# Gamma on two weight matrices: from GpSimd, in transposed layout, to ScalarE, in stored layout with transposing returns

### What is the reference?

```python
xn = _layernorm(x)                                  # x: 2 x 8192 x 1024
x + attn(xn) + ffn(xn)

def attn(x):                                        # 16 heads of 64
    q, k, v = split(_rmsnorm(x, scale1) @ qkv_w.T)
    q, k = phi(q), phi(k)                           # phi(t) = exp(-0.5 t^2)
    kv = einsum('bhnd,bhne->bhde', k, v)
    z = 1 / (einsum('bhnd,bhd->bhn', q, k.sum(2)) + 1e-6)
    out = einsum('bhnd,bhde,bhn->bhne', q, kv, z)
    x = x + gamma * (out @ proj_w.T + proj_b)
    hdd = gelu(_rmsnorm(x, scale2) @ conv1_w.T + conv1_b)
    return x + gamma * (hdd @ conv2_w.T + conv2_b)

def ffn(x):                                         # fp4 by blocks of 16 before each product
    h = silu(fp4(x) @ fp4(w_gate).T) * (fp4(x) @ fp4(w_up).T)
    return fp4(h) @ fp4(w_down).T
```

### What was edited?

Gamma scales the columns of the transposed weights, that is the rows of the stored ones. So the weights are now handed over untransposed, and ScalarE multiplies each row (one per partition) by its own gamma. The 8 tiles of the projection and the 16 of the second convolution are jobs of the slots, one in each key/value step from the 22nd on; their results go to DRAM and come back by transposing transfers. GpSimd's two multiplications and the loads for the second are gone, and the rule for a second job in a key/value step looks at the last two jobs and not at the last one.

```diff
-    folds = [('w', kc) for kc in range(8)] + [('p', r) for r in range(8)]
+    folds = [('w', kc) for kc in range(8)]
+    gammas = [('p', r) for r in range(8)] + [('c', r) for r in range(16)]
...
-    pool = {'g': 3.2, 'u': 3.2, 'd': 3.2, 'p': 3.6, 'w': 0.6}
+    pool = {'g': 3.2, 'u': 3.2, 'd': 3.2, 'p': 1.2, 'w': 0.6, 'c': 1.2}
...
-            if kind == 'kv' and k in dve and items and items[-1].beat == b:
+            if kind == 'kv' and k in dve and any(
+                    it.beat == b and it.kind in dve for it in items[-2:]):
                 break
...
+        if kind == 'kv' and a > T_all // 3 and gammas:
+            items.append(Item(*gammas.pop(0), b))
+            cp -= 0.6
...
-    for k in [2, 4] + [3] * 4 + [2] * 7:
+    for k in [2, 4, 4, 3, 3]:
...
+        def pj_load(j):
+            for r in range(8):
+                it = item_of['p', r]
+                sp.wait_ge(L_st[it.slot], it.store)
+            sp.wait_ge(P_k, 2 * T_all)
+            engine.dma_start(pj[j][:], d_pjf[:, j * 128:(j + 1) * 128],
+                             transpose=True).then_inc(L_pj, 16)
+
+        def c2_load(m):
+            for r in range(16):
+                it = item_of['c', r]
+                sp.wait_ge(L_st[it.slot], it.store)
+            sp.wait_ge(P_pj, 2 * T_own)
+            for k in range(6):
+                sp.wait_ge(L_oa[k], xo_all[k])
+            engine.dma_start(c2[m][:], d_c2f[:, m * 128:(m + 1) * 128],
+                             transpose=True).then_inc(L_c2, 16)
...
-                for kc in range(8):
-                    engine.dma_start(pj[kc][:], d_pjf[kc * 128:(kc + 1) * 128, :]
-                                     ).then_inc(L_pj, 16)
                 for t in range(4):
                     xo_load(t)
+                for j in range(8):
+                    pj_load(j)
...
+            if 0 < b - first_beat['unit'] < 5:
+                for m in range(4):
+                    c2_load(4 * (b - first_beat['unit'] - 1) + m)
...
+            else:
+                g = it.r if it.kind == 'p' else it.r // 2
+                ac.wait_ge(L_job[sl], it.load)
+                ac.wait_ge(L_const[4], 16)
+                if it.before:
+                    ac.wait_ge(L_st[sl], it.before)
+                engine.activation(out[sl][:], val[sl][:], AF.Copy, scale=gcol[:, g:g + 1]
+                                  ).then_inc(A_fold, 1)
...
-            elif it.kind == 'p':
-                gp.wait_ge(L_job[sl], it.load)
-                gp.wait_ge(L_const[4], 16)
-                if it.before:
-                    gp.wait_ge(L_st[sl], it.before)
-                engine.tensor_tensor(out[sl][:], val[sl][:], gam[:], ALU.mult
-                                     ).then_inc(G_out, 1)
-                gp.wait_ge(G_out, it.pool)
...
-        def c2_fold(f):
-            gp.wait_ge(P_pj, 2 * T_own)
-            for k in range(6):
-                gp.wait_ge(L_oa[k], xo_all[k])
-            gp.wait_ge(L_cw[fold_st[f]], 16 * fold_use[f])
-            engine.tensor_tensor(c2[f - 16][:], cst[fold_st[f]][:], gam[:], ALU.mult
-                                 ).then_inc(G_c2, 1)
...
-                pe.wait_ge(G_c2, 16)
+                pe.wait_ge(L_c2, 256)
```

More of the change, by code:

```diff
@@ L147, in make_plan @@
             room -= 1
+        if kind == 'kv' and a > T_all // 3 and gammas:
+            items.append(Item(*gammas.pop(0), b))
+            cp -= 0.6
         cd = min(cd, 8.0)
         cp = min(cp, 10.0)
-    assert not jobs, jobs
+    assert not jobs and not gammas, jobs
     return beats, items
@@ L171, in build_nc @@
     d_gamma = din('gamma', [1, C])
+    d_gcol = din('gamma_c', [128, 8])
     d_pb = din('proj_b', [1, C])
@@ L174, in build_nc @@
     d_qkvT = din('qkv_wT', [C, 3 * C])
-    d_projT = din('proj_wT', [C, C])
+    d_proj = din('proj_w', [C, C])
     d_c1T = din('conv1_wT', [C, HID])
-    d_c2T = din('conv2_wT', [HID, C])
+    d_c2 = din('conv2_w', [C, HID])
     d_wg = din('w_gate', [IFF, C])
@@ L194, in build_nc @@
     d_pjf = dtmp('pjf', [C, C], BF16)
+    d_c2f = dtmp('c2f', [C, HID], BF16)
     beats, items = make_plan(T_all, T_own)
@@ L229, in build_nc @@
             it.q = n_quant
-        if it.kind in 'gudxhp':
+        if it.quant:
             n_pool += 1
             it.pool = n_pool
-        if it.kind == 'w':
+        if it.kind in 'wpc':
             n_fold += 1
@@ L248, in build_nc @@
     hitem = {a: item_of['h', a] for a in unit_order}
[L252 to L256, removed]
+    fold_st = [f % 6 for f in range(16)]
+    fold_last = [max(f for f in range(16) if fold_st[f] == k) for k in range(6)]
     fold_loads, fold_ops = {}, {}
     f, b = 0, first_beat['unit']
-    for k in [2, 4] + [3] * 4 + [2] * 7:
+    for k in [2, 4, 4, 3, 3]:
         if f == 0:
@@ L267, in build_nc @@
         f += k
-    assert f == 32, f
+    assert f == 16, f
     xo_buf = [(t if t < 10 else t - 6) % 4 if t < 10 or t >= 12 else t - 6
@@ L287, in build_nc @@
     L_xn = sems('l_xn1_', 4)
-    L_const = sems('l_const', 5)
+    L_const = sems('l_const', 6)
     L_id = sem('l_ident')
@@ L299, in build_nc @@
     L_cw = sems('l_cw', 6)
+    L_c2 = sem('l_c2')
     L_x2T = sem('l_x2T')
@@ L355, in build_nc @@
     G_xo = sem('g_xo')
-    G_c2 = sem('g_c2')
     P_tr = sem('p_tr')
@@ L393, in build_nc @@
     c1bc = lin('c1bsb', [128, 16], F32)
-    gam = lin('gamsb', [128, C], F32)
+    gcol = lin('gcol', [128, 8], F32)
     ones1 = lin('ones1sb', [1, 128], BF16)
@@ L439, in build_nc @@
     rowt = at('rowt', [1, C], F32, A0 + 40 * KB)
+    grow = at('grow', [1, C], F32, A0 + 23 * KB)
     ident = at('ident', [128, 128], BF16, A0 + 44 * KB)
@@ L612, in cw_load @@
             k = fold_st[f]
[L613 to L618, removed]
+            if f >= 6:
+                sp.wait_ge(A_c1, f - 5)
             if k == 0:
@@ L628, in cw_load @@
                 sp.wait_ge(G_xo, T_own)
[L629 to L633, removed]
+            engine.dma_start(cst[k][:], d_c1T[(f // 2) * 128:(f // 2 + 1) * 128,
+                                              (f % 2) * C:(f % 2 + 1) * C]
+                             ).then_inc(L_cw[k], 16)
+        def pj_load(j):
[14 more added lines that the diff above has]
+                             transpose=True).then_inc(L_c2, 16)
         engine.dma_start(ident[:], d_ident[:]).then_inc(L_id, 16)
@@ L744, in own_norm @@
             prev = it.prev
-            if prev.kind == 'w':
+            if not prev.quant:
                 ac.wait_ge(A_fold, prev.fold)
@@ L764, in c1_fold @@
                 ac.wait_ge(L_oa[k], xo_all[k])
-            ac.wait_ge(L_cw[fold_st[f]], 16 * fold_use[f])
+            ac.wait_ge(L_cw[fold_st[f]], 16 * (f // 6 + 1))
             ac.wait_ge(L_const[1], 16)
@@ L949, in scalar_program @@
                         ac.wait_ge(G_xo, T_own)
[L950 to L954, removed]
+                        ac.wait_ge(A_c1, fold_last[m // 4] + 1)
                     ac.wait_ge(L_const[2], 16)
@@ L967, in scalar_program @@
             for f in fold_ops.get(b, []):
-                if f < 16:
-                    c1_fold(f)
+                c1_fold(f)
             if b:
@@ L1160, in src_of @@
             if it.kind == 'p':
-                return d_projT[rows, :]
+                return d_proj[rows, :]
+            if it.kind == 'c':
+                return d_c2[it.r // 2 * 128:(it.r // 2 + 1) * 128,
+                            it.r % 2 * C:(it.r % 2 + 1) * C]
             if it.kind == 'g':
@@ L1174, in dst_of @@
                             ].rearrange("(i p) c -> p i c", p=128)
+            if it.kind == 'c':
+                return d_c2f[it.r // 2 * 128:(it.r // 2 + 1) * 128,
+                             it.r % 2 * C:(it.r % 2 + 1) * C]
             rows = slice(it.r * 128, (it.r + 1) * 128)
@@ L1246, in oat_load @@
                 gp.wait_ge(A_c1, 16)
-                gp.wait_ge(G_c2, 16)
             engine.dma_start(oat[t % 2][:], d_oa[t * 128:(t + 1) * 128, :]
@@ L1275, in gpsimd_program @@
             load(it)
-        engine.dma_start(gam[:], d_gamma.partition_broadcast(128)).then_inc(L_const[4], 16)
+        engine.dma_start(gcol[:], d_gcol[:]).then_inc(L_const[4], 16)
+        engine.dma_start(grow[:], d_gamma[:]).then_inc(L_const[5], 16)
         for n, (d_b, dst) in enumerate(((d_pb, gpb), (d_c2b, gc2b))):
@@ L1281, in gpsimd_program @@
             gp.wait_ge(L_row, 16 * (n + 1))
-            gp.wait_ge(L_const[4], 16)
-            engine.tensor_tensor(dst[:], rowt[:], gam[0:1, :], ALU.mult).then_inc(G_row, 1)
+            gp.wait_ge(L_const[5], 16)
+            engine.tensor_tensor(dst[:], rowt[:], grow[:], ALU.mult).then_inc(G_row, 1)
         for b, (kind, a) in enumerate(beats):
@@ L1302, in gpsimd_program @@
                 oat_store(T_own - 1)
-            for f in fold_ops.get(b, []):
-                if f >= 16:
-                    c2_fold(f)
             for it in by_round[b]:
@@ L1559 @@
         'c1bc': col(L0_attn_conv1_b),
```

(6 more changed lines are left out.)

### Where does the old version spend its time?

The page is one execution under the profiler, slowest core; times in us unless marked ns, Lnnn a source line. Parts: engine busy times, 40 slices in busy tenths (PEclk is TensorE's granted clock), DMA queues, the critical chain, the costliest instruction groups (busy, mean ns, idle before and its releaser), DMA issues.

```text
span 1475.3 us, 20701 instructions; the slowest of 8 cores (1464.7 to 1475.3 us)
## 1 busy us (share of the span) xinstructions
PE 1342.7 (91%) x6496; PEld 611.6 (41%) x6496; DVE 1054.7 (71%) x1256; ACT 689.0 (47%) x1017; POOL 543.6 (37%) x474
## 2 busy tenths in 40 slices
PE   2799999888899999888778879999999999999998
PEld 1344444433444444333233334444444456444443
DVE  3588888788999993798469999899798966111111
ACT  4477768555688867666272433235324522300000
POOL 3324343555433341467626563444343332100000
PEclk9999999999999999999989989999999999999999
DMA  9698889878654339589982635534434169895981
GB/s 280 202 241 216 253 241 189 235 205 205 194 140 132 85 97 250 132 211 236 237 274 90 155 107 135 153 93 108 108 115 121 51 118 190 175 190 138 185 176 72
DMA packets 273867, 248.39 MB, mean 168 GB/s; under 512 B 224848, under 2 KB 224864, under 8 KB 273760
## 3 DMA queue, kind: packets, MB, share of 16 engines
q1 hardware_dynamic: 234768, 113.85, 37.5%
q0 software_dynamic: 30928, 108.05, 23.0%
q10 hardware_dynamic: 8064, 25.17, 5.9%
HBM read 129.56 MB, written 64.49 MB: 132 GB/s over the span
## 4 chain that ended last, share of the span: by engine, by line
PE 44%; DVE 18%; DMA 15%; issue 12%; ACT 4%; POOL 3%; SPq 2%; DVEq 0%; ACTq 0%; POOLq 0%
PE ps L1470 15%; PE ps L1517 8%; PE ps L1499 8%; PE ps L1488 5%; DVE val L1034 5%; DMA val<-w_gate 4%; DVE scl L1019 4%; DMA xn2d<-xn 3%; PE ps L1317 3%; DMA val<-w_up 3%; PE ps L1350 2%; DVE scl L1022 2%; SPq L607 2%; DVE bnb L985 2%; POOL out L1186 2%
## 5 line engine op out<-in xcount | busy, mean ns | idle before, releaser
L1317 PE MATMUL ps<-w,xT 128*128 128x512 bf16 x2048 | 468.1, 386 | 42.6 <-ACT vext L790 21.9
L1186 POOL TENSOR_TENSOR out<-val,scl 128x1024 bf16<-128x1024 f32 x126 | 246.0, 1952 | 520.5 <-DVE val L1037 520.3
L1470 PE MATMUL ps<-rg,xqT 128*128 128x512 bf16 (+1 forms) x1536 | 316.4, 366 | 31.3 <-DVE val L1130 29.6
L1317 PEld LDWEIGHTS ps<-w,xT 128*128 128x128 bf16 x2048 | 199.3, 99 | 283.7 <-issue 69.1
L1470 PEld LDWEIGHTS ps<-rg,xqT 128*128 128x128 bf16 x1536 | 150.1, 99 | 193.2 <-issue 47.7
L1027 DVE TENSOR_TENSOR val<-val,inv 128x1024 f32<-128x1024 f32 x126 | 186.4, 1480 | 13.9 <-DVE inv L1025 0.9
L814 ACT ACTIVATE mag<-val 128x1024 f32<-128x1024 f32 x126 | 132.5, 1052 | 107.5 <-DVE val L1027 104.7
L1037 DVE SCALAR_TENSOR_TENSOR val<-mag,val 128x1024 f32<-128x1024 f32 x126 | 167.9, 1332 | 13.8 <-DVE val L1034 0.9
L1034 DVE SCALAR_TENSOR_TENSOR val<-mag,val 128x1024 f32<-128x1024 f32 x126 | 167.3, 1328 | 12.3 <-ACT mag L814 12.3
L1019 DVE TENSOR_REDUCE scl<-val 128x64 f32<-128x1024 f32 x126 | 152.0, 1206 | 29.0 <-DMA val<-w_gate 15.3
L1517 PE MATMUL ps<-wd,hqT 128*128 128x512 bf16 x704 | 154.0, 382 | 2.1 <-DMA hqT<-hqd 2.1
(11 more groups left out here) (91 smaller groups left out, 1227.2 us busy)
## 6 DMA issues: line engine op xcount, KB each, us to landing
xb<-x_all SPq DMA_DIRECT2D x64, 512.0 KB, 5.6
cst<-conv_wT SPq DMA_DIRECT2D x32, 512.0 KB, 7.0
val<-w_gate POOLq DMA_DIRECT2D x22, 512.0 KB, 6.0
val<-w_up POOLq DMA_DIRECT2D x22, 512.0 KB, 6.1
val<-w_down POOLq DMA_DIRECT2D x22, 512.0 KB, 5.1
hqd<-out POOLq DMA_DIRECT2D x44, 256.0 KB, 2.9
xo<-x_all SPq DMA_DIRECT2D x16, 512.0 KB, 6.3
oad<-xo POOLq DMA_DIRECT2D x16, 512.0 KB, 5.8
```

Of the source, the lines that this page charges most:

```text
L1186: engine.tensor_tensor(blk(out[sl][:]), blk(val[sl][:]), scl[sl][:].unsqueeze(2).broadcast_to([128, 64, QB]), ALU.mult).then_inc(G_out, 1)
L1317: mm = engine.matmul(bank[:], xt[:, kc, i * 128:(i + 1) * 128], wq_[part, kc][:, hh * 512:(hh + 1) * 512], start=kc == 0, stop=kc == 7)
L1470: mm = engine.matmul(bank[:, 0:w], xqT[kc][:, t * 128:(t + 1) * 128], ring[occ % 2][m][kc][:, 0:w], start=kc == 0, stop=kc == 7)
```

### How long did it take before?

| | |
|---|---|
| time, median of 3 runs | 1479.37 us (1472.65 to 1490.36) |
| profiled execution: time, span of its slowest core | 1477.23 us, 1475.3 us |
| TensorE matmuls busy | 1342.7 us (91%) |
| VectorE busy | 1054.7 us (71%) |
| ScalarE busy | 689.0 us (47%) |
| GpSimd busy | 543.6 us (37%) |
| VectorE block multiply, line 1027, all 126 | 186.4 us |
| ScalarE fold of first-convolution weights, line 767 | 16 of 1145 ns |
| GpSimd fold of projection weights, line 1195 | 8 of 2422 ns |
| transfer engines busy, 200 to 300 us and 300 to 400 us | 0.95 and 0.75 |
| projection weights: loads issued from, first matmul at | 550.3 us, 599.0 us |

### Did it help?

New time over old: 1.068, so slower.

| | before | changed kernel |
|---|---|---|
| comparable runs, us | 1472.65 to 1490.36 | 1578.4, 1579.5, 1592.33 |
| ratio | | 1.068, interval 1.0571 to 1.079 |
| profiled execution: time, span of its slowest core | 1477.23, 1475.3 us | 1579.5, 1577.9 us |

A fourth run of the changed kernel, at 1758.38 us with one half of the chip at a lower clock, is left out of the ratio.

What follows compares the result with a forecast made beforehand. It took VectorE, held up by GpSimd's folds, not TensorE, to limit the first feed-forward units. From 1479 us it took 23 (units) and 13 (projection folds), added 6 (key/value charge): 1449 us, 1430 to 1470 in 8 of 10 cases.

Steps and rivals of the forecast that it cites:

- the charge for the key/value stage: Key/value stage: 6 us lost to 24 added ScalarE folds, 16 more tiles of transfers and six slots turning over two tiles a step.
- late loads as the strongest way to lose: Key/value stage: 24 steps each lose about 1.5 us to late loads or blocked ScalarE, 36 us, ending at 1479 us.
- the wrong worry: Key/value stage: 16 more tiles of 0.75 MB meet transfer engines already 0.75 to 0.95 busy; part of the 6 us charge.
- right mechanism: First feed-forward units: GpSimd's 16 gamma folds hold up VectorE's multiply, 2.90 us against 1.30 us elsewhere, and TensorE waits for its product.
- 23 us: First feed-forward units: total gain from removing 16 GpSimd folds, 20 us of TensorE idle time and 3 us of clock.
- 20 us of TensorE's idle time: First feed-forward units: 20 of 24 us idle time, seen in three stretches of 40 us, gained by removing GpSimd's folds.
- these transfers come in time for their own use: Transposing returns have slack: projection weights issued at 550 us, used at 599 us; second convolution starts several units after its loads.
- The 13 us from the projection folds: Key/value stage: 13 us gained by moving folds to ScalarE; seven of eight fell where TensorE waited 18.3 us for value copies.

### Why was the prediction wrong?

**The main cause: slots that come round after three steps.** The key/value stage runs its side jobs in six SBUF slots. Before the change a step brought one quantisation and every other step a fold, so a slot's next quantisation came four steps later. With a fold in each step it came three steps later, and since a job is finished two steps after its own, GpSimd could issue the next load only in the step before it was needed, behind VectorE's rounding and its own multiplication. VectorE then waited 141.8 us in 20 waits for loads of feed-forward weights (19.9 us before), and steps 26 to 43 took 15.8 us each in place of 9.5, 107.4 us more in all. With the slots shared out by kind, so that quantisations keep a turnover of four steps, the changed kernel takes 1468.0 us in place of 1578 to 1592 us. The kernel before, with nothing changed but that the quantisations of steps 22 to 42 are forced into three slots, takes 1573.68 us in its one run.

**The step that failed was the charge for the key/value stage.** The prediction set 6 us for ScalarE's folds, 12 MB more of transfers and six slots turning over two tiles in a step; the time to the first projection matmul grew by 119.7 us. It named late loads as the strongest way to lose, but priced that at 1.5 us a step and 36 us in all, just the size of the gain; from step 26 to step 43 a step lost 6.3 us. What was missing is that the wait is not the tail of one transfer: it is a ring of load (4.6 us in one step of the trace), VectorE's scaling and rounding (6.0 us), GpSimd's multiplication, store issue and load issue (3.1 us) that sets the step at about 14 to 16 us as soon as the slack of one step is gone. The rows to add up were in the trace of the kernel before: the load of a weight tile took 6.0 us, four large VectorE passes 1.2 to 1.5 us each, GpSimd's multiplication 1.95 us, together some 13 us against a step of 8 us. The slot rule had to be followed to see which job the load waits for.

**The transfers were the wrong worry.** The prediction feared transfer engines that were 0.75 to 0.95 busy. From 300 to 500 us, in the slow steps, they were 0.50 to 0.52 busy, and the loads for the slots landed after a median of 5.7 us from 300 to 400 us, 5.5 us before the change: they were issued late. With the slots shared by kind the transfer engines moved 249 to 258 GB/s without the loss.

**The units: right mechanism, about 14 us for 23 us.** The prediction held that GpSimd's folds of the second convolution's weights hold up VectorE's multiply and through it TensorE. Without them the multiply took 1.23 us in place of 2.90 us, and the units were 17.7 us shorter on the slowest core. Cores differ by up to 9 us there, so the mean of all eight tells more: it fell by 13.8 us, from 589.95 to 576.14 us, and with the slots shared by kind to 574.79 us. The page "SBUF — State Buffer" of the Trainium skill, section "SBUF: two separate sides", states that VectorE and GpSimd share a pair of ports as an exclusive lock, which a VectorE operation with two SBUF inputs and a GpSimd operation that reads SBUF hold for the whole instruction. The trace of the kernel before agrees: a multiply that began at 809.95 us, 0.18 us behind a pair of GpSimd's folds that ran from 809.77 us for 4.65 us, took 5.57 us and so ended 1.1 us after the pair. The prediction counted 20 us of TensorE's idle time as gained; on the slowest core it fell from 24.2 to 12.0 us in 120 us. Of what was left, 8.8 us lie in 40 us in which the transfer engines were at 1.01, and ScalarE waited 18.3 us for the first convolution's weights (6.7 us before), whose loads are issued between the transposing transfers of the second convolution. The prediction checked that these transfers come in time for their own use, which they did, but not what they do to others. That they cost the units time is an argument from these waits; no run shows it by itself.

**The 13 us from the projection folds did not come.** Seven of these GpSimd operations lay where TensorE had waited 18.3 us, and the prediction counted on their removal. In the changed kernel the ring hides any gain. With the slots shared by kind, some of it shows in steps 26 to 43: VectorE's multiply took 1.23 us there in place of 1.52 us on the slowest core, and as a mean of all eight cores these steps took 149.1 us in place of 159.2 us. But the four steps before them took 38.2 us in place of 27.0 us, and the projection began only 2.4 us earlier (593.6 and 596.0 us, means again). ScalarE now waited for the loads of the folds in its fixed order, from 215 to 520 us 52.8 us in 17 waits, and TensorE 27.8 us for ScalarE's square. So the wait moved from VectorE to ScalarE. Whether the folds alone, without these waits, are worth 13 us was not tried.

### What carries over to other kernels?

When jobs of a new kind join a pool of buffers, count for each old kind how many steps now lie between two users of a buffer, and subtract the steps until it is released: if what is left is less than a load plus the work that must end before its issue, the pipeline becomes a ring, and every step costs the ring's whole length, here 14 to 16 us. Give a new kind its own buffers before blaming its bytes or its operations. And on an engine with a fixed order, a small operation that waits for a load holds up everything behind it, so its load must lead by more than its landing time.

### What was not expected of the hardware?

The transfer engines carried the added traffic: 258 GB/s at a busy share of 1.01 from 300 to 400 us, with the fold slots apart, where the kernel before moved 203 GB/s at 0.75 in the same place. The loads for the slots did come later there: they landed after a median of 8.2 us (5.7 to 14.1), against 5.5 us (4.2 to 7.6). With a turnover of four steps VectorE waited only 8.1 us for weights all the same, from 215 to 520 us.

In the slow steps of the changed kernel, from 300 to 500 us, TensorE's granted clock went down to 0.80 and 0.76, while TensorE was busy for 61 and 57 of 100 us. From step 26 to step 43 its matmuls with the key and value weights averaged 440 ns in place of 393 ns. No matmul stands in the ring that set the step, so this should have added little there; no run shows it by itself.
